# A causal mask moved from TensorE's products into VectorE's minimum, with a layer norm computed one batch ahead

**Profiler page.** One profiled execution on the slowest core, in us unless ns is written; L12 is line 12 of the kernel. 1 busy time (PEld: TensorE's weight loads), 2 busy tenths in 40 slices (PEclk: granted clock), 3 DMA queues, 4 the chain that ended last, 5 costly groups with the idle time before them and its releaser, 6 DMA issues. The chain is left out here.

```text
span 1960.8 us, 29766 instructions
## 1 busy us (share of the span) xinstructions
PE 1767.4 (90%) x8898; PEld 916.3 (47%) x8898; DVE 1319.7 (67%) x3721; ACT 827.1 (42%) x2962; POOL 709.1 (36%) x903
## 2 busy tenths in 40 slices
PE   6889898989898989898989898989999877499997
PEld 3445555555555555555555545454545444133322
DVE  3657677777868687777777777777777655644443
ACT  1445454444545454545454545454545522122221
POOL 2444343343434334343433434343433320133332
PEclk9789999999999999999999999999999988699998
DMA  4000101010101010101010101010002243399983
GB/s 179 22 12 1 56 1 55 0 55 0 43 12 43 12 43 12 43 12 43 12 43 12 43 12 43 12 43 12 32 12 94 96 173 123 126 361 379 375 278 43
DMA packets 36515, 145.46 MB, mean 74 GB/s; under 512 B 3120, under 2 KB 3376, under 8 KB 32112
## 3 DMA queue, kind: packets, MB, share of 16 engines
q1 hardware_dynamic: 29296, 127.01, 16.8%
q0 software_dynamic: 7168, 17.83, 4.1%
HBM read 118.08 MB, written 26.76 MB: 74 GB/s over the span
## 5 line engine op out<-in xcount | busy, mean ns | idle before, releaser
L458 ACT ACTIVATE ex<-psum,low 128x128 f32<-128x128 f32 (+1 forms) x1024 | 416.6, 421 | 458.7 <-DVE low L663 458.7
L404 POOL TENSOR_SCALAR ex<-ex,rden 128x128 f32<-128x128 f32 (+1 forms) x512 | 404.9, 806 | 513.3 <-DVE cmul L672 513.3
L907 PE MATMUL psum<-wqkv_sb,xnT 128*128 128x512 f32 x768 | 355.8, 608 | 0.8 <-issue 0.8
L663 DVE TENSOR_REDUCE low<-psum 128x2 f32<-128x256 f32 (+1 forms) x512 | 259.6, 548 | 77.5 <-PE psum L937 77.5
L907 PE MATMUL psum<-wo_sb,oT 128*128 128x512 f32 x512 | 233.6, 611 | 33.8 <-ACT pexp L498 28.9
L907 PEld LDWEIGHTS psum<-wqkv_sb,xnT 128*128 128x128 f32 x768 | 140.6, 193 | 155.0 <-issue 155.0
L458 ACT ACTIVATION_READ_ACCUMULATOR ex<-psum,low 128x1 f32 x1024 | 211.2, 206 | 0.0
L681 DVE SCALAR_TENSOR_TENSOR diff<-ex,cmul 128x128 f32<-128x128 f32 (+1 forms) x512 | 189.4, 431 | 25.4 <-POOL ex L404 25.3
L383 POOL TENSOR_SCALAR ve<-mv 128x1 f32<-128x1 f32 x96 | 25.6, 267 | 441.3 <-DVE mv L628 441.3
L907 PEld LDWEIGHTS psum<-wo_sb,oT 128*128 128x128 f32 x512 | 97.8, 196 | 148.5 <-issue 142.7
L466 ACT COPY diffT<-psum 128x384 f32<-128x384 f32 x256 | 111.9, 500 | 127.0 <-PE psum L917 127.0
(11 more groups left out here) (169 smaller groups left out, 2529.7 us busy)
## 6 DMA issues: line engine op xcount, KB each, us to landing
w_slot<-wexp SPq DMA_DIRECT2D x32, 2304.0 KB, 11.4
table<-row SPq DMA_DIRECT2D x16, 576.0 KB, 2.8
xt<-x SPq DMA_DIRECT2D x16, 512.0 KB, 3.3
ct<-ctx SPq DMA_DIRECT2D x16, 512.0 KB, 3.2
x<-x SPq DMA_DIRECT2D x16, 512.0 KB, 3.2
out<-x SPq DMA_DIRECT2D x16, 512.0 KB, 2.7
wqkv_sb<-wqkv SPq DMA_DIRECT2D x3, 1024.0 KB, 8.8
wo_sb<-wo SPq DMA_DIRECT2D x1, 2048.0 KB, 15.0
```

Source lines behind the costliest of these rows:

```text
L404: ins = nc.gpsimd.tensor_scalar(ex[:, j % 2, 2 * h, s], ex[:, j % 2, 2 * h, s], rden[:, j % 2, k:k + 1], None, ALU.mult)
L458: ins = nc.scalar.activation(ex[:, j % 2, q, s], psum[:, q, s], ACT.Exp, bias=low[:, j % 2, k:k + 1], scale=-1.0, accum_out=den[:, j % 2, ...
L663: ins = vec.tensor_reduce(low[:, j % 2, at:at + 2], psum[:, 2 * h:2 * h + 2, t * P:P + 2 * t * P], AX.X, ALU.min)
L907: return nc.tensor.matmul(out_, lhsT, rhs, start=start, stop=stop)
```

**Old kernel.**

| | before |
|---|---|
| device time, median of three | 1957.85 us (1955.16 to 1964.84) |
| the profiled execution: its time, its span | 1962.56 us, 1960.8 us |
| TensorE products busy | 1767.4 us, 90% of the span |
| VectorE busy | 1319.7 us, 67% |
| ScalarE busy | 827.1 us, 42% |
| GpSimd busy | 709.1 us, 36% |
| mean granted TensorE clock | 0.966 of full speed |

**Task.**

```python
x = x + attn(layernorm(x))
...
mask = triu(full((T, T), -inf), k=1)              # T = 256
s1 = einsum('bhtd,bhsd->bhts', q1, k1) * scale + mask
s2 = einsum('bhtd,bhsd->bhts', q2, k2) * scale + mask
a1, a2 = softmax(s1), softmax(s2)
diff = a1 - lam * a2
out = einsum('bhts,bhsd->bhtd', diff, v)          # then group norm over each head, then @ Wo
```

**Change tried.** The triangle is no longer multiplied into PSUM. VectorE's minimum of each map adds the mask (zeros, then the triangle) to the scores, writes the sum back to PSUM and takes the row minimum in the same instruction. The layer norm of x is computed in the second half of the round before (for batch r+2 in round r), with its load moved along. The normalised rows for the router are made in the next round's first half in place of the end of the round; the router's products come ahead of the transposes of xn; seven of the eight aggregations of the group statistics come ahead of the last unit; one sort step moves; and in slots 7 to 9 TensorE and ScalarE have a new order. The core of the diff (waits, index arithmetic and the `more` arguments are cut):

```diff
@@ TensorE, scores @@
-                for _, q in maps:
-                    diagonal = psum[:, q, 0:4 * P].rearrange("p (a b) -> p a b", a=2)[:, :, 0:P]
-                    nc.tensor.matmul(diagonal, ident_b[:, :], tri_b[:, :, :], start=True, stop=False, skip_group_check=True)
...
-                                               start=False, stop=(t == 1), skip_group_check=True)
+                                               start=(t == 0), stop=(t == 1), skip_group_check=True)
@@ VectorE, lowest @@
+    mask = tab[:, TRI:TRI + 2 * P]
...
                 for t in range(TT):
-                    at = 4 * t + 2 * h
-                    ins = vec.tensor_reduce(low[:, j % 2, at:at + 2], psum[:, 2 * h:2 * h + 2, t * P:P + 2 * t * P],
-                                            AX.X, ALU.min)
+                    s = slice(t * P, P + 2 * t * P)
+                    for q in (2 * h, 2 * h + 1):
+                        ins = vec.tensor_tensor_reduce(psum[:, q, s], psum[:, q, s], mask[:, P - t * P:2 * P], 1.0, MASKED,
+                                                       ALU.add, ALU.min, low[:, j % 2, 4 * t + q:4 * t + q + 1])
                 ins.then_inc(head_low[h], 1)
@@ VectorE, first half of a round @@
+                if s4:
+                    if not isinstance(r, int) or r > 2:
+                        dve.wait_ge(row_done, (r - 2) * 16)
+                    for t in range(TT):
+                        normalise(1, TT + t, x1[:, t, :], row[:, t, 0:D], r - 2)
                 if s2:
                     lowest(1, 0)
-                if s1:
-                    dve.wait_ge(x_in, (r + 1) * 16 + 16)
-                    for t in range(TT):
-                        measure(0, t, xt[:, t, :])
+                if rd.key == -1:
+                    normal_rows(r + 1)
                 if s2:
                     reciprocals(0)
-                if s1:
-                    for t in range(TT):
-                        normalise(0, t, xt[:, t, :], xn[:, t, :])
...
-                if s1:
-                    halves(turns, "xnT1", xnT[:, 2:4, :])
...
                         vec.tensor_scalar(rnm[:, t:t + 1], rmx[:, t:t + 1], -1.0, None, ALU.mult).then_inc(rmax_in, 1)
+                if s1:
+                    halves(turns, "xnT1", xnT[:, 2:4, :])
@@ VectorE, second half @@
+            if s1 and more:
+                normal_rows(r + 2)
             if s3 and not last:
                 residual(1)
...
+            if s2:
+                emptied(dve, sums, f"pv{UNITS - 2}")
+                alone(dve)
+                for j in range(UNITS - 1):
+                    vec.bn_aggr(gmv[:, j, :], go6[:, j, :])
             if s1:
                 lowest(UNITS, 0)
             unit(9)
...
-                for j in range(UNITS):
-                    ins = vec.bn_aggr(gmv[:, j, :], go6[:, j, :])
-                ins.then_inc(gstat, 1)
+                vec.bn_aggr(gmv[:, UNITS - 1, :], go6[:, UNITS - 1, :]).then_inc(gstat, 1)
...
             mixed(1)
-            if s3:
-                if not rd.first(3):
-                    dve.wait_ge(row_done, (r - 1) * 16)
-                for t in range(TT):
-                    normalise(1, TT + t, x1[:, t, :], row[:, t, 0:D])
@@ ScalarE @@
-                if s1:
-                    halves(turns, "xnT0", xnT[:, 0:2, :])
                 if s4:
                     route(0)
                     route(1)
+                if s1:
+                    halves(turns, "xnT0", xnT[:, 0:2, :])
...
+            if s3:
+                for q in range(2):
+                    halves(turns, f"pT{q}", prT[:, :, q * P:(q + 1) * P])
             if s2:
                 exponentials(UNITS - 1, 1)
             if s3:
-                for q in range(2):
-                    halves(turns, f"pT{q}", prT[:, :, q * P:(q + 1) * P])
                 halves(sums, "vx1", vx[:, 2:4, :])
@@ TensorE, slots 1 and 7 to 9 (visit: the scores of a unit, collect: its product with v) @@
-            if s1:
-                pe.wait_ge(normed[0], (r + 2) * TT)
-                turn_chunks("xnT", xn)
             if s4:
...
                     product(f"route{t}", [[(rT[:, c, t * P:(t + 1) * P], wr_sb[:, c, :]) for c in range(KC)]], EXPERTS)
+            if s1:
+                pe.wait_ge(normed[0], (r + 2) * TT)
+                turn_chunks("xnT", xn)
...
-            unit(7)
+            visit(7)
             if s3:
                 turn_weights(0)
                 turn_weights(1)
+            collect(5)
+            if s3:
                 context_v(1)
             late(7)
             if s3:
                 turn_weights(2)
                 turn_weights(3)
+
+            collect(6)
             if s1:
...
                 turn_queries(0)
-
-            unit(8)
...
             late(8)
             if s1:
-                turn_queries(1)
                 emptied(pe, turns, "kT")
                 emptied(pe, turns, "qT0")
                 if s2:
                     pe.wait_ge(head_done[0], r * UNITS + UNITS)
                 scores([(0, 0)])
-            if s2:
-                weigh(UNITS - 1)
+                turn_queries(1)
+            collect(7)
```

More of the change, by code:

```diff
@@ L36 @@
 MASKED = 1e30
-STEPS = [0, 2, 10, 8, 9]
-HALFWAY = [0, 2, 2, 4, 9]
+STEPS = [0, 0, 10, 4, 9]
+HALFWAY = [0, 0, 2, 3, 9]
 SLOTS = 8
@@ L192, in attention @@
     ident = tab[:, IDENT:IDENT + P]
-    ident_b = sb("ident_b", [P, P], BF16)
-    tri_b = sb("tri_b", [P, 2, P], BF16)
+    mask = tab[:, TRI:TRI + 2 * P]
     gnw, gnb = sb("gnw", [P, UNITS]), sb("gnb", [P, UNITS])
@@ L227, in attention @@
     free = {n: sem(f"bank{n}_free") for n in range(4, 8)}
-    stats, ve_in, rooted, normed = ([sem(f"{n}_{m}") for m in ("first", "later")]
-                                    for n in ("stats", "ve_in", "rooted", "normed"))
+    measured, stats, ve_in, rooted, normed = ([sem(f"{n}_{m}") for m in ("first", "later")]
+                                              for n in ("measured", "stats", "ve_in", "rooted", "normed"))
     k_roped, rope_sum = sem("k_roped"), sem("rope_sum")
@@ L274, in rounds @@
                 body(r + 1, loop, "a")
-            body(B - 2, loop, "b")
+            body(B - 2, loop, "b", more=False)
         else:
@@ L298, in _ @@
         sp.dma_start(ct[:, :, :], rows_of(ctx, 0)).then_inc(ctx_in, 16)
+        sp.wait_ge(normed[0], TT)
+        sp.dma_start(xt[:, :, :], rows_of(x, 1)).then_inc(x_in, 16)
         sp.wait_ge(zeroed, 3)
@@ L335, in body @@
                 weights(7)
[L336 to L340, removed]
             if 4 in rd.stages:
@@ L344, in body @@
                 sp.dma_start(rows_of(table, r - 2), row[:, :, :]).then_inc(row_done, 16)
+            if 1 in rd.stages and more:
+                sp.wait_ge(normed[0], TT * (r + 3))
+                alone(sp)
+                sp.dma_start(xt[:, :, :], rows_of(x, r + 3)).then_inc(x_in, 16)
             if 3 in rd.stages and 2 in rd.stages:
@@ L357, in _ @@
             body(r, ROUNDS[r])
-        with nc.sync.Fori(2, B - 2) as r:
+        with nc.sync.Fori(2, B - 3) as r:
             body(r, ROUNDS["loop"])
+        body(B - 3, ROUNDS["loop"], more=False)
         body(B - 2, ROUNDS["loop"], more=False)
@@ L372, in _, with body @@
         pool.sem_inc(sorted_in, 1)
-        def body(r, rd, part="ab"):
+        def body(r, rd, part="ab", more=True):
             turns, sums = rd.at(r)
@@ L421, in body @@
                 root(1, r - 1, 0)
+            if s1 and more:
+                root(0, r + 2, 0)
+                root(0, r + 2, 1)
+            if s3:
                 root(1, r - 1, 1)
@@ L596, in _ @@
         vec.tensor_scalar(gnb[:, :], col[:, GB:GB + UNITS], 1.0 - LAMBDA_INIT, None, ALU.mult)
-        vec.tensor_copy(ident_b[:, :], ident)
-        vec.tensor_scalar(neg_qb[:, :], col[:, QB:QB + 2], -1.0, None, ALU.mult)
-        vec.tensor_copy(tri_b[:, :, :], tab[:, TRI:TRI + 2 * P].rearrange("p (a b) -> p a b", a=2)).then_inc(made, 1)
+        vec.tensor_scalar(neg_qb[:, :], col[:, QB:QB + 2], -1.0, None, ALU.mult).then_inc(made, 1)
         dve.wait_ge(made, 2)
@@ L621, in after, with measure, normalise @@
                 dve.wait_ge(step[stage], batch[stage] * STEPS[stage] + steps[stage])
-            def measure(later, n, src):
+            def measure(later, n, src, b):
                 k = 2 * later + n
-                after(3 if later else 1, vec.bn_stats(st6[:, k, :], src))
+                vec.bn_stats(st6[:, k, :], src).then_inc(measured[later], 1)
+                per = 2 * TT if later else TT
+                dve.wait_ge(measured[later], b * per + (n + 1))
                 alone(dve)
                 vec.bn_aggr(mv[:, k, :], st6[:, k, :]).then_inc(stats[later], 1)
-            def normalise(later, n, src, dst):
+            def normalise(later, n, src, dst, b):
                 k, per = 2 * later + n, (2 * TT if later else TT)
-                dve.wait_ge(rooted[later], batch[3 if later else 1] * per + (n + 1))
```

(54 more changed lines are left out.)

**After the run.** The kernel now needs 3.2% less time.

The kernel after takes 1891.16 us (median of four, 1889.75 to 1902.66), before 1956.51 us in the same comparison: ratio 0.9681, 95% interval 0.9633 to 0.9729, 65 us less. The profiled execution of after took 1902.66 us with a span of 1900.9 us, the longest of its four.

The account below looks back on a forecast made before the run. The prediction took TensorE to bound the batch loop: 1,958 us less 68 (mask products) less 35 (moved waits) plus about 20 (longer minimum) gives 1,875 us, range 1,838 to 1,925 us.

Parts of the forecast that it names:

- The mask products are worth 68 us, all on the engine that sets the end: TensorE's 512 mask products removed: 0.53 us for four, about 68 us for 128 such groups.
- The moved waits are worth 2 to 3 us a round, some 35 us: TensorE's waits between rounds, together 4.5 us a round: 2 to 3 us a round saved, some 35 us.
- The longer minimum fills VectorE and gives back 15 to 30 us: VectorE's minimum, four instructions a head pair, not two: adds 5 to 10 us a round, gives back 15 to 30 us.
- A masked minimum of 0.65 us or more each makes VectorE take over: Rival: VectorE's round reaches 99 busy us, some 105 with waits; kernel near 2,050 us; slower by over 0.5%: chance 0.12.

**Why the time came out near the forecast, and the sum behind it did not.**

The forecast was 1,875 us and the time is 1,891 us. The direction was right, but for another reason than the one that was given: of the three terms of the sum one was half again too large (68 us, 45 measured) and two were less than half of what was measured (35 against 75, about 20 against 51), and the errors cancelled. That the number came out so near was luck. **The main cause of the gain is the order, and in it the layer norm of x a batch ahead. The order alone, with the mask products kept, took 1885.56 us, 75 us less than before, where the whole change took 65 us off. The mask's move gains nothing: with it alone in the old order the kernel took 1981.68 us, 21 us more than before.** (A round is cut into slots 0 to 9; all engines go through them once for each batch.)

- *The mask products are worth 68 us, all on the engine that sets the end.* They were priced by 0.53 us for four, from their start to that of the score products. Without any mask in the new order the kernel takes 1840.45 us against 1885.56 with the products: 45 us. A middle slot got shorter by 0.44 us and not by 0.53 (9.83 to 9.39 us between the starts of score products), since the products ahead of them took up 0.09 us of it; and TensorE's listed waits rose from 11.5 to 18.0 us in 1,000 us. In the old order it was 33.5 us: shorter products ran into the old waits, and the clock of TensorE fell (granted 0.98 in the steady stretch, not 1.00; the output product took 9.86 us and not 7.11 in some rounds).
- *The moved waits are worth 2 to 3 us a round, some 35 us.* Less than half of it. With the order alone TensorE's listed waits fell from 57.8 to 11.5 us in 1,000 us, and the round from 98.9 to 93.5 us. The step that failed was to count the waits at 4.5 us a round and then to halve them, without looking at where VectorE had room. Before the change VectorE ran the layer norm of x, some 3.5 us, between the group variance and the router's row maxima, for which the output product waited, and then stood idle for the output product itself:

VectorE's timeline of the kernel before:

```profile
819.39 0.68 DVE L626 BATCH_NORM_STATS2 st<-xt 128x6 f32<-128x512 f32 x1
...
822.61 0.60 DVE L633 TENSOR_SCALAR xn<-xt,mv,rstd 128x512 f32<-128x512 f32 x1 [0.46 <-POOL rstd L385]
...
828.47 0.21 DVE L814 TENSOR_REDUCE rmx<-psum 128x1 f32<-128x64 f32 x1
...
844.12 0.69 DVE L710 TENSOR_TENSOR x<-x,psum 128x512 f32<-128x512 f32 x1 [5.73 <-PE psum L907]
```

  The layer norm begins at 819.39 and the last row of xn at 822.61; the row maxima come at 828.47; at 844.12 VectorE ends an idle time of 5.73 us. The new order puts the layer norm into that idle time. With only the layer norm put back into the new order (mask products kept) the kernel takes 46 us more and TensorE waits 2.6 us a round for the router's exponentials again, behind which its clock falls in six rounds; with only the row normalisations put back 29 us more; with only the old slots 7 to 9 14 us more.
- *The longer minimum fills VectorE and gives back 15 to 30 us.* Its length was forecast nearly right: 5 to 10 us a round, 4.6 measured. Its price was not: 51 us in the new order and 54 in the old. The step that failed is to read the price from VectorE's busy share. VectorE is busy for 830 of 1,000 us, by no means full, and yet TensorE waits, since the minimum stands in a chain (scores, minimum, exponentials, the next scores) and ahead of the small operations that TensorE waits for where a round ends: 1.15 us for the group statistics (0.8 without any mask), 0.8 us for the exponentials in slot 7 (no listed wait without any mask). A plain minimum made longer by 0.26 us a pair, with no mask and no more instructions, costs 38 us. The rest comes together with a stall of 2.9 us in each round where VectorE's loop turns and with instruction transfers; that these are its cause is argued from the trace and not shown by a run.
- *What the prediction did not see:* the first round. The layer norm of the second batch waits 11.6 us for a load behind the weights, and TensorE 6.6 us for it. By estimate from these 6.6 us the order would be worth some 6 us more without that wait.
- *A masked minimum of 0.65 us or more each makes VectorE take over.* It did not come to that: 1.23 us for four, so 0.31 us each.

So in the new order the mask's two sides are 45 us gained and 51 lost, the order is 75 gained, and 75 + 45 - 51 is 69, against 65 measured in another comparison.

**What to carry to other kernels.**

Price a move from an engine that is full to one that has slack by the waits behind the moved work, not by the busy share: 0.29 us more in a chain that is passed 16 times a round went with a price of 51 us, more than the 45 us of the products that it replaced, on an engine that is still idle for 17% of the time. Look first for work that stands ahead of something the bottleneck waits for, while its own engine stands idle a few microseconds later; moving such work added no instruction here, and the new order was the whole gain. When two ideas come in one change, run each alone: the kernel that leaves the mask on TensorE (0.9612 of before, 0.9567 to 0.9658) is at least as good here as the whole change (0.9681, 0.9633 to 0.9729).

**What the runs showed of the hardware.**

- The add of a mask in PSUM with a row minimum in one instruction starts every 0.22 to 0.25 us for 128 columns and every 0.38 us for 256, though its records are 0.31 and 0.46 us long and its accumulator reads 0.14. The Trainium skill, "VectorE: DVE Perf Modes", section "Two Vector instructions with no wait between them", says that such an operation is two instructions, the main one and an accumulator read; the trace shows both, 342 and 342 against 684.
- With the masked minimum in the old order TensorE's clock fell once in each of ten rounds: in four behind a wait of 2.29 us, where four products took up to 3.64 us and not 1.96 (granted 0.53), in six behind a wait of 3.1 us, where the output product took up to 9.8 us and not 7.11 (granted 0.75 from 934 to 945 us). With the mask left out in the old order the granted clock of the steady stretch was 0.98 and not 1.00, so taking work away from TensorE gave back a part of what it saved.
- VectorE's loop with the masked minimum had instruction transfers in every round (87 packets in all, against 27 without it) and, in the new order, a stall of 2.9 us at its turn, in ten of ten rounds; the same loop without it had 0.3 us. In the old order the packets were 88 and no stall was listed: VectorE waited there for TensorE anyway.
